# The scratch of the k and q stacks as plain parts of 128 rows, read back by four transfers per stack

### What does this kernel compute?

```
# 16 heads of 32; _ln normalises over the 32 entries of a head
q = _ln((layernorm(x) @ Wq + bq).reshape(b, s1, H, HD), qn_w, qn_b)
k = _ln((y_main @ Wk + bk)..., kn_w, kn_b)          # 112 rows
k_dca = _ln((y_dca @ Wkv_dca + ...)[:, :, 0], ...)  # 16 rows
ctx = softmax(q k^T * SCALE) v + softmax(q k_dca^T * SCALE) v_dca
x = x + ctx @ Wo + bo
...
x = x + fake_quant(relu(fake_quant(layernorm(x)) @ fake_quant(kernel) + fake_quant(bias)))
```

### What was edited?

Before, each part was stored twice, into the two slots in which it stands, already in the order of the stack, so that a stack could be read by one transfer of 128 rows of 4 KB. Now each part is stored once, as it stands in SBUF (128 rows of 1 KB), and each stack is read by four transfers, one for each slot of 32 partitions, with four pieces of 1 KB for each partition. The stores per batch go from eight to four, the reads from two to eight; the bytes stored halve (1 MB to 512 KB a batch), the bytes read stay at 1 MB. The semaphores count accordingly.

```diff
-        kstack_in, qstack_in = parity_signal("kstack_in"), parity_signal("qstack_in")
+        kstack_in, qstack_in = parity_signal("kstack_in", 64), parity_signal("qstack_in", 64)
-        q_put, k_put = signal("q_put", 4, 16), signal("k_put", 4, 16)
+        q_put, k_put = signal("q_put", 2, 16), signal("k_put", 2, 16)
...
-            def put(N, which, slots, t, done):
-
-                for slot in slots:
-                    sp.dma_start(stack_scratch[N.parity, which, HD * slot:HD * (slot + 1)].rearrange("d g n -> g d n"),
-                                 flat(t)).then_inc(done.sem, 16)
+            def spread(N, stack, which, parts, landed):
+
+                for slot, part in enumerate(parts):
+                    sp.dma_start(stack[HD * slot:HD * (slot + 1), N.parity].rearrange("p g c n -> p g (c n)"),
+                                 stack_scratch[N.parity, which, part].rearrange("(g d) n -> d g n", d=HD)
+                                 ).then_inc(landed.sem(N), 16)
...
+                    put = stack_scratch[N.parity]
...
-                    put(N, 0, (0, 2), k_hi[:], k_put)
+                    sp.dma_start(put[0, 0], flat(k_hi[:])).then_inc(k_put.sem, 16)
                     sp.wait_ge(*klo_ready.of(N))
-                    put(N, 0, (1, 3), k_lo[:], k_put)
+                    sp.dma_start(put[0, 1], flat(k_lo[:])).then_inc(k_put.sem, 16)
                     sp.wait_ge(*qhi_ready.of(N))
-                    put(N, 1, (0, 1), q_hi[:], q_put)
+                    sp.dma_start(put[1, 0], flat(q_hi[:])).then_inc(q_put.sem, 16)
                     sp.wait_ge(*qlo_ready.of(N))
-                    put(N, 1, (2, 3), q_lo[:], q_put)
+                    sp.dma_start(put[1, 1], flat(q_lo[:])).then_inc(q_put.sem, 16)
                     if N.has(2):
                         sp.wait_ge(*shifted_ready.of(N.back(2)))
                     sp.wait_ge(*k_put.of(N))
-                    sp.dma_start(k_stack[:, N.parity].rearrange("p g c n -> p g (c n)"), stack_scratch[N.parity, 0]
-                                 ).then_inc(kstack_in.sem(N), 16)
+                    spread(N, k_stack, 0, (0, 1, 0, 1), kstack_in)
                     sp.wait_ge(*q_put.of(N))
-                    sp.dma_start(q_stack[:, N.parity].rearrange("p g c n -> p g (c n)"), stack_scratch[N.parity, 1]
-                                 ).then_inc(qstack_in.sem(N), 16)
+                    spread(N, q_stack, 1, (0, 0, 1, 1), qstack_in)
...
-    stacks = nc.dram_tensor("stack_scratch", (2, 2, 128, 4, 512), FP16, kind="Internal").ap()
+    stacks = nc.dram_tensor("stack_scratch", (2, 2, 2, 128, 512), FP16, kind="Internal").ap()
```

### Where does the old version spend its time?

How to read it: one execution, slowest core, us unless ns; L and a number is a source line. 1 busy time by engine, 2 the same in 40 slices (tenths; PEclk the granted TensorE clock), 3 DMA queues, 4 the chain that set the end, 5 groups by cost and what they waited for, 6 DMA issues and landing times.

```text
span 569.8 us, 7677 instructions
## 1 busy us (share of the span) xinstructions
PE 375.6 (66%) x2383; PEld 298.7 (52%) x2383; DVE 291.5 (51%) x813; ACT 210.6 (37%) x389; POOL 191.3 (34%) x285
## 2 busy tenths in 40 slices
PE   0257718479494959495959594959494949486751
PEld 0025515378383747374747473748383838375630
DVE  1663512775363646364747463736463646353542
ACT  1044412245252525252625252625352525242212
POOL 9000400234151424243434243434343333332332
PEclk9997566789796979697979597959797989775775
DMA  8510050231414151515151515151515050404001
GB/s 277 210 55 30 26 171 0 96 101 50 147 54 144 46 171 46 169 40 177 41 175 46 171 38 177 39 177 33 183 35 181 27 161 27 160 25 143 20 1 55
DMA packets 39524, 55.92 MB, mean 98 GB/s; under 512 B 7736, under 2 KB 26428, under 8 KB 39484
## 3 DMA queue, kind: packets, MB, share of 16 engines
q1 hardware_dynamic: 37952, 54.02, 29.2%
q10 hardware_dynamic: 1532, 1.42, 0.8%
HBM read 33.93 MB, written 21.50 MB: 97 GB/s over the span
## 4 chain that ended last, share of the span: by engine, by line
DMA 33%; PE 24%; issue 12%; SPq 4%; ACT 2%; POOL 2%; DVE 1%; ACTq 0%; POOLq 0%; DVEq 0%
DMA k_stack<-stack_scratch 18%; DMA stack_scratch<-k_lo 15%; PE bank L1066 14%; PE bank L1139 4%; SPq L311 3%; PE bank L1277 2%; PE bank L1189 1%; ACT k_hi L526 1%; PE bank L1204 1%; PE bank L1181 1%; PE bank L1170 1%; POOL wq_raw L461 0%; ACT wkv_raw L622 0%; DMA out<-finals 0%; POOL f_small L426 0%
## 5 line engine op out<-in xcount | busy, mean ns | idle before, releaser
L890 DVE TENSOR_REDUCE neg_max<-bank 128x4 f32<-128x448 f32 (+1 forms) x128 | 45.2, 414 | 112.6 <-PE bank L1139 112.6
L439 POOL TENSOR_TENSOR k_lo<-wkv_raw,k_hi 128x448 f16<-128x448 f32 x16 | 17.0, 1061 | 252.6 <-issue 237.9
L1139 PE MATMUL bank<-k_stack,q_stack 128*128 128x128 f16 x256 | 26.9, 268 | 107.7 <-issue 95.2
L1139 PEld LDWEIGHTS bank<-k_stack,q_stack 128*128 128x128 f16 x256 | 22.0, 122 | 116.9 <-issue 116.4
L1170 PE MATMUL bank<-v_aug,prob_store 128*128 128x66 f32 x512 | 72.3, 288 | 16.1 <-ACT prob_store L611 12.6
L1170 PEld LDWEIGHTS bank<-v_aug,prob_store 128*128 128x128 f32 x512 | 67.9, 204 | 20.1 <-ACT prob_store L611 14.4
L611 ACT ACTIVATE prob_store<-bank,exp_scale 128x512 f32<-128x512 f32 x64 | 42.0, 681 | 32.4 <-PE bank L1151 32.4
L526 ACT ACTIVATE cT_hi<-bank 128x512 fp32r<-128x512 f32 x16 | 9.6, 597 | 116.6 <-PE bank L1277 116.6
L454 POOL TENSOR_TENSOR finals<-seg_out 128x128 f32<-128x128 f32 x64 | 31.1, 486 | 39.4 <-DVE seg_out L903 36.1
L622 ACT ACTIVATE wkv_raw<-bank,affine 128x448 f32<-128x448 f32 (+1 forms) x32 | 22.4, 748 | 45.2 <-PE bank L1204 45.1
L1015 DVE TENSOR_REDUCE f_small<-wo_raw 128x1 f32<-128x512 f32 x16 | 11.0, 686 | 54.1 <-POOL wo_raw L430 54.1
(11 more groups left out here) (195 smaller groups left out, 963.0 us busy)
## 6 DMA issues: line engine op xcount, KB each, us to landing
k_stack<-stack_scratch SPq DMA_DIRECT2D x16, 512.0 KB, 7.2
q_stack<-stack_scratch SPq DMA_DIRECT2D x16, 512.0 KB, 3.8
x_in<-in_x SPq DMA_DIRECT2D x16, 256.0 KB, 4.1
stack_scratch<-k_hi SPq DMA_DIRECT2D x32, 128.0 KB
stack_scratch<-k_lo SPq DMA_DIRECT2D x32, 128.0 KB
stack_scratch<-q_hi SPq DMA_DIRECT2D x32, 128.0 KB
stack_scratch<-q_lo SPq DMA_DIRECT2D x32, 128.0 KB
out<-finals SPq DMA_DIRECT2D x16, 256.0 KB, 4.2
```

Of the source, the lines that this page charges most:

```text
L890: v.tensor_reduce(neg_max[:, HG * gr:HG * (gr + 1), seg], s4[:, :, lo:hi], AX.X, ALU.max, negate=True).then_inc(max_ready.sem, 1)
L1139: last = mm(bank[4 + gr % 2][:, P * h:P * (h + 1)], q_stack[:, b.parity, h, gr], k_stack[:, b.parity, h, gr], start=True, stop=True)
```

### How fast was the old version?

| | before |
|---|---|
| median of three runs | 570.86 us (570.58 to 571.43) |
| profiled execution, its own time | 571.64 us |
| its span in the profile | 569.8 us |
| mean granted TensorE clock | 0.812 of full speed |
| TensorE matmul busy | 375.6 us (66%) |
| VectorE, ScalarE, GpSimd busy | 51%, 37%, 34% |
| DMA moved | 55.92 MB in 39524 packets, 98 GB/s in the mean |

### What did the forecast say?

It took the stacks' round trip through DRAM, not an engine, as the bound. Per step 5.2 us plus 0.8 us for the clock, 6.0 us times 16, is 96 us: 571 less 96 gives 475 us, 8 in 10 between 456 and 502.

### Faster or slower?

New time over old: 0.8071, so faster.

| | before | after |
|---|---|---|
| median | 570.72 us (570.19 to 571.43, 4 runs) | 462.64 us (456.63 to 467.12, 4 runs) |
| ratio to before | 1 | 0.8071, 95% interval 0.7994 to 0.8147 |
| profiled execution, its span | 569.8 us | 465.3 us |
| mean granted TensorE clock in it | 0.812 | 0.864 |
| TensorE matmul busy | 375.6 us | 362.9 us |

The change makes the kernel 19% faster. The profiled execution of the new kernel is its longest (467.12 us), which the ratio leaves out as disturbed; its span is 104.5 us shorter than that of before. Of these 104.5 us TensorE's idle time gives 91.8 by the table, and shorter matmuls at a higher granted clock give 12.7. The trace after holds only 2353 of the 2383 matmul records, though.

The account below looks back on a forecast made before the run.

Parts of the forecast that it names:

- The round trip bounds the kernel: Before the scores, the stacks' trip through DRAM, not an engine, sets the pace; TensorE idles 95.2 us, about 6 per batch.
- The old stores use about four of 16 engines because their outer dimension is four: Old stack stores: 87 GB/s at DMA share 0.27; plain 128-row stores should use all engines, k_lo landing near 282.0, not 285.1.
- The shorter pause keeps the clock up, worth 0.8 us a step: TensorE's granted clock, fallen to 0.50 before the scores, stays up with a shorter pause: 0.8 us added to each step's saving.
- The scores start when the last q read lands, 5.2 us earlier: Scores in the step shown: start near 289.3 instead of 294.5 after eight reads and their landing, saving 5.2 us.
- TensorE's own order bars more than about 7 us a step, as its idle time is then used up: Limit on the gain in a step: no more than about 7 us, TensorE's idle time then being used up.
- The way to a slower kernel, that transfers in pieces of 1 KB run at 87 GB/s: Stack transfers: stores end near 285 as before, reads take 12.1 us instead of 9.4; kernel near 614 us; slower 0.03.
- the 285 of the prediction: Rate in GB/s of the old q read, taken for the new reads: 1.05 MB in 3.7 us.

### Why was the prediction right in its mechanism, and 12 us too slow?

**The main cause.** The kernel became faster because the stacks' round trip through DRAM got short enough to leave the critical path: TensorE's idle time before the scores fell from 107.7 us to 4.8 us. The old stores were the fault: they wrote each part twice, and along a slowest dimension of four, at 87 GB/s with the DMA engines busy for 0.27 of their time. By runs that varied one of the two, all with the reads in four transfers:

| stores | slowest dimension 4 | slowest dimension 128 |
|---|---|---|
| each part twice | 573.9 us | 463.4 us |
| each part once | 474.5 us | 462.6 us (the change) |

The 463.4 us are the median of four executions of which one was shorter, 445.8 us at a mean granted clock of 0.916 against 0.871 to 0.879. Either remedy by itself brings nearly everything, 99 us by halving the bytes and 110 us by the order of rows, and the two together bring 111 us. They do not add up because both shorten the same wait, and it cannot become shorter than nothing. The third part of the change, four reads per stack instead of one, gains nothing by itself: with the old stores and four reads the kernel took 573.9 us against 569.4.

**"The round trip bounds the kernel": right.** TensorE's idle time before the first scores, 107.7 us in all, fell to 4.8 us, and its whole idle time fell from 194.2 to 102.4 us. The prediction took 95.2 us for the idle time before the scores; that is only the part of the 107.7 us that ended with "issue".

**"The old stores use about four of 16 engines because their outer dimension is four": right.** A share of 0.27 was read as four engines of 16. Stored once in the same order the share was 0.26 to 0.28 again, at 80 GB/s; stored twice along 128 rows it was 0.60, at 198 GB/s. A packet of 1 KB took 46 ns in the median in both orders, but four were under way at once in the old one and eleven in the new one. The Trainium skill, "DMA: Bandwidth & Descriptors", section "Why a DMA increments its semaphore by 16 and not by 1", states that a transfer is split over the largest number of engines up to 16 that divides the slowest dimension of both its sides; by that rule the old stores run on four and the plain ones on 16, and the traces agree with the share of 0.27 and with four packets at once. None of them shows the engines one by one.

**"The shorter pause keeps the clock up, worth 0.8 us a step": right in its direction, and the size by luck.** No row stood behind the 0.8 us. Over the whole execution TensorE's matmuls took 375.6 us before and 362.9 us after, which is 0.8 us for each of 16 batches, but some records are missing from the trace after, and in the mean of thirteen steady steps they took 20.6 us before and 20.3 us after. The work behind the scores became shorter (the transposes for the output projection took 16.7 us before and 13.2 after), and the probabilities times v became longer (72.3 and 81.0 us), as in most steps the stretch at the lower clock now falls there.

**"The scores start when the last q read lands, 5.2 us earlier": this term was mis-sized.** The prediction put the last landing 12.2 us after the first store, and took it as the start of the scores. Both parts were off. The stores landed sooner: in the step shown the reads of k could be issued 3.8 us after the first store and not 4.9, and eight issues took 3.6 us and not 4.3 (the 0.54 us that was taken for each was the issue of a store; a read took 0.45), so the last read landed about 10.1 us after the first store. And the scores did not wait for it: they started 13.5 us after the first store, held by the chain through GpSimd, ScalarE and TensorE. The two errors offset each other: in the mean of the steps the scores started 17.9 us after the first store before and 12.7 us after, which is the 5.2 us, by luck. The rest of the gain lies between the scores and the next first store, and the prediction gave that stretch no more than its 0.8 us. In all, a steady step became 6.7 us shorter (28.8 and 22.1 us from first store to first store; 6.5 us counted by the output projection's transposes, 28.70 and 22.24), 6.4 us of them idle time of TensorE. The prediction had 6.0 us, which is 96 us in all. The medians differ by 108 us. Of the 102.9 us that TensorE no longer waits before the scores, 11 us stand as idle time at other places of its program: 7.4 us more before the probabilities times v, where it waits for ScalarE's exponentials, and 2.7 us more at the feed-forward product, which are missing records.

**"TensorE's own order bars more than about 7 us a step, as its idle time is then used up": right.** A steady step had 8.1 us of idle time before and has 1.8 us after, and it became 6.7 us shorter. The length that is left goes with the granted clock: steps of the changed kernel at 0.85 take 23.3 to 23.4 us, at 0.92 they take 21.5 to 21.7, and at 1.00 they take 19.1 to 19.9. With GpSimd's 1.3 us addition moved behind the feed-forward stage's work, the kernel took 447.2 us instead of 462.6, with steps as long within 0.2 us at 0.85 and 0.92, but with six of thirteen at 1.00 instead of three. Whether the moved addition kept the clock up is not shown.

**The way to a slower kernel, that transfers in pieces of 1 KB run at 87 GB/s, did not come about.** The stretches with the reads in pieces of 1 KB moved 237 to 240 GB/s, about what those in pieces of 4 KB moved (205 to 241), though less than the 285 of the prediction, and a store of 128 KB landed 1.7 to 1.8 us after its issue, in the median. That way also let the stores end as late as before, though they have half the bytes: stored once in the old order, at 80 GB/s, they let the reads of k be issued 5.4 us after the first store, not 8.0.

### What carries over to other kernels?

Look at the DMA share beside the GB/s of a stretch in which an engine waits for transfers: a low share at a low rate, with more in the queue, suggests that few engines work, and the slowest dimension of the transfer's two sides is the first thing to look at. Store so that this dimension is the 128 rows, and let the read do the reordering, where its slowest dimension is still 32. A wait that is shortened only pays until something else sets the pace, and a gain of a few per cent is then looked for in steps at the same granted clock, as it can come with the clock alone. Two remedies for one wait are tried one at a time, and the gain of one says little of the gain of both.

### What did the runs show of the hardware that was not expected?

- The price of issuing a transfer grew along a run of slow stores. In the step shown of the kernel before, the old q_lo stores, issued last, took 2.86 us of SyncE for two, while two k_hi stores of the same shape, issued first, took 1.08 us; stored once in the same order each took about 0.52 us.
- The length of a step of the changed kernel goes with the clock that TensorE is granted in it: 23.3 to 23.4 us at 0.85, 21.5 to 21.7 at 0.92, 19.1 to 19.9 at 1.00, with the same transfers and, but for the last, the same matmuls. Its executions go the same way, 467.1 us at 0.864 and 456.6 us at 0.884; with the parts stored twice along 128 rows one took 445.8 us at 0.916.
- A stretch of 2.00 us in which TensorE was busy for 0.75 us was followed by 4.4 us at a granted clock of 0.50, although TensorE was busy for 4.18 us of them.
- Whether 128 KB are stored along four or along 128 rows changes how many packets are under way (four against eleven in the median), and not how long a packet of 1 KB takes (46 ns in both).
